# W2 loaded by halves of its rows, and loads, products and splits of a recurrent-layer kernel placed anew

## What was changed

W2 is loaded as two halves of its rows, where it was two halves of its columns, and each piece is turned and split accordingly; the two loads go after ring loads 3 and 11 (0 and 9 before). Stage 2 loads 7 t in two parts, where it was 11; stage 3 keeps 14. The places of `nat` loads, sums, products and low parts are new. PE turns the unit matrix 16, 8, 6, 8 and 12 times ahead of units 11, 26, 73, 102 and 141, where it did so 8 times ahead of unit 348. The last 38 units (24 before) take three banks where the others take five.

```diff
 STAGES = (
-    (0, 0, 6, 0, (6, 16), (0,), (0, 1, 1, 1, 1, 3, 5, 5, 5, 6, 15, 17, 17, 17), "keep"),
-    (0, 4, 7, 0, (6, 16), (1,), (1, 1, 2, 2, 2, 4, 4, 5, 8, 10, 10, 10, 11, 13, 15), "last"),
-    (4, 0, 7, 11, (16, 27), (2, 0), (0, 5, 5, 5, 6, 6, 11, 16, 17, 21, 21, 21, 21, 26, 26), "keep"),
-    (4, 4, 7, 14, (13, 30), (0, 2), (5, 6, 9, 11, 15, 17, 17, 23, 23, 27), "last"),
+    (0, 0, 6, 0, (11, 15), (0,), (0, 3, 3, 3, 3, 3, 3, 4, 8, 10, 12, 12, 15), "keep"),
+    (0, 4, 7, 0, (8, 16), (2,), (0, 2, 2, 4, 4, 4, 4, 4, 6, 6, 8, 14, 14, 14, 15), "last"),
+    (4, 0, 7, 7, (13, 23), (3, 0), (3, 3, 3, 3, 3, 5, 8, 13, 15, 15, 18, 22, 23, 23), "keep"),
+    (4, 4, 7, 14, (14, 30), (2, 1), (1, 1, 4, 4, 12, 14, 15, 18, 21, 23, 25, 29), "last"),
 )
 SPREAD = (
-    (1, 3, 53, 104),
-    (2, 0, 102, 92),
-    (2, 29, 90, 13),
-    (2, 80, 118, 21),
-    (3, 1, 24, 37),
-    (3, 26, 77, 38),
-    (3, 77, 116, 36),
-    (3, 84, 114, 1),
-    (3, 92, 131, 10),
+    (1, 2, 62, 104),
+    (2, 3, 104, 107),
+    (2, 39, 104, 21),
+    (2, 62, 100, 2),
+    (3, 0, 24, 28),
+    (3, 20, 83, 37),
+    (3, 68, 130, 40),
+    (3, 58, 88, 2),
+    (3, 101, 123, 11),
 )
-FILL = {348: 8}
+FILL = {11: 16, 26: 8, 73: 6, 102: 8, 141: 12}
...
-    NARROW = 24
+    NARROW = 38
...
-    W2_LOADS = (0, 9)
-    w2_v = W2.rearrange("(j p) s -> p j s", p=P)
+    W2_LOADS = (3, 11)
+    w2_v = W2.rearrange("(h j p) s -> h p j s", p=P, j=JT)
...
-        SETS.update({32 + q: EARLY + q for q in range(SETN - EARLY)})
+        SETS.update({35 + q: EARLY + q for q in range(SETN - EARLY)})
...
-        W2S = {7 + 3 * m if m < SC else 41 + 3 * (m - SC): m for m in range(OH * SC)}
+        W2S = {12 + 3 * m if m < SC else 51 + 3 * (m - SC): m for m in range(OH * SC)}
...
-                        sp.dma_start(w2_half, w2_v[:, :, :BANK]).then_inc(w2_loaded[0], 16)
+                        sp.dma_start(y[:, :, :], w2_v[0]).then_inc(w2_loaded[0], 16)
...
-                        sp.dma_start(w2_half, w2_v[:, :, BANK:]).then_inc(w2_loaded[1], 16)
+                        sp.dma_start(y[:, :, :], w2_v[1]).then_inc(w2_loaded[1], 16)
...
-                n, c, oh = w2_piece(m)
-                if m % SC == 0:
+                n, c = divmod(m, SC)
+                if c == 0:
...
-                    mm = pe.transpose(pbank[m % 2][:, j * P:(j + 1) * P],
-                                      w2_half[:, oh * JT + j, c % NC * P:(c % NC + 1) * P], ident[:, :])
+                    mm = pe.transpose(pbank[m % 2][:, j * P:(j + 1) * P], y[:, j, c * P:(c + 1) * P], ident[:, :])
...
-                    if i == LAST and p < NC:
-
-                        u = part_end(LAST) + max(0, p - NC + 2)
                     lows.setdefault(u, []).append((i, p))
```

More of the change, by code:

```diff
@@ L223, in rec_kernel @@
         block = ctx.enter_context(nc.Block())
[L226 to L231, removed]
         def out_half(n):
@@ L507, in split_w2 @@
             def split_w2(m):
-                _, c, oh = w2_piece(m)
-                cols = slice(oh * BANK, (oh + 1) * BANK)
+                n, c = divmod(m, SC)
+                cols = slice(n * BANK, (n + 1) * BANK)
                 dve.wait_ge(w_hi_ready, m + 1)
@@ L579, in high_w2 @@
             def high_w2(m):
-                _, c, oh = w2_piece(m)
+                n, c = divmod(m, SC)
                 act.wait_ge(w2_turned, m + 1)
-                nc.scalar.copy(w_hi[:, c, oh * BANK:(oh + 1) * BANK], pbank[m % 2][:, :]).then_inc(w_hi_ready, 1)
+                nc.scalar.copy(w_hi[:, c, n * BANK:(n + 1) * BANK], pbank[m % 2][:, :]).then_inc(w_hi_ready, 1)
             act.wait_ge(b2_loaded, 32)
```

## The program it belongs to

```python
B, T, S = 1024, 24, 1024          # all float32
h = sigmoid(einsum('bts,st->bs', x, W1) + b1)     # x [B,T,S], W1 [S,T]
y = h @ W2.T + b2                                 # W2 [S,S], y [B,S]
```

## Baseline

| | us |
|---|---|
| median of 3 runs | 306.35 |
| profiled execution, its own time | 305.98 |
| its span | 304.2 |
| PE busy | 256.7 (84%) |
| VectorE (DVE) busy | 246.7 (81%) |
| GpSimd (POOL) busy | 240.0 (79%) |
| ScalarE (ACT) busy | 57.1 (19%) |
| mean granted TensorE clock | 0.961 |

### Its profile

One profiled execution on the slowest core, in us unless ns is written; L12 is line 12 of the kernel. 1 busy time (PEld: TensorE's weight loads), 2 busy tenths in 40 slices (PEclk: granted clock), 3 DMA queues, 4 the chain that ended last, 5 costly groups with the idle time before them and its releaser, 6 DMA issues.

```text
span 304.2 us, 4878 instructions
## 1 busy us (share of the span) xinstructions
PE 256.7 (84%) x1697; PEld 217.3 (71%) x1697; DVE 246.7 (81%) x464; ACT 57.1 (19%) x99; POOL 240.0 (79%) x109
## 2 busy tenths in 40 slices
PE   0809687898198999999789779998999989899995
PEld 0709577787094878888678658886888868788684
DVE  0306979899588968878999969999998989899953
ACT  4103213422016100010060000040151010500130
POOL 2599999305799999999993999999993997989500
PEclk9978979999789999999799979999999999999999
DMA  7999999999999999999999999999999999999103
GB/s 229 392 387 386 386 387 386 386 387 387 387 387 386 385 387 385 387 386 386 386 386 386 387 396 387 397 381 388 387 386 403 388 387 386 386 387 363 63 34 138
DMA packets 56411, 109.47 MB, mean 360 GB/s; under 512 B 3642, under 2 KB 3650, under 8 KB 56388
## 3 DMA queue, kind: packets, MB, share of 16 engines
q1 hardware_dynamic: 55792, 107.06, 95.8%
q10 hardware_dynamic: 596, 2.11, 1.7%
HBM read 104.97 MB, written 4.19 MB: 359 GB/s over the span
## 4 chain that ended last, share of the span: by engine, by line
PE 39%; POOL 23%; DMA 19%; issue 11%; DVE 3%; ACT 2%; SPq 1%; POOLq 1%; DVEq 0%; ACTq 0%
PE xbank L368 20%; PE pbank L467 14%; POOL nat L680 12%; POOL nat L672 11%; DMA ring<-in_r_x 11%; DMA nat<-in_r_x 8%; PE pbank L420 2%; PE xbank L420 2%; DVE acc L504 2%; ACT hbank L625 1%; POOLq L167 1%; PE pbank L457 1%; DVE h_lo L519 1%; ACT h_hi L620 1%; SPq L327 1%
## 5 line engine op out<-in xcount | busy, mean ns | idle before, releaser
L504 DVE SCALAR_TENSOR_TENSOR acc<-xbank,w,acc 128x256 f32<-128x256 f32 (+1 forms) x360 | 197.3, 597 | 29.6 <-PE xbank L368 25.5
L368 PE MATMUL xbank<-ident,ring 128*128 128x128 f32 x1104 | 175.8, 282 | 32.4 <-DMA ring<-in_r_x 27.2
L368 PEld LDWEIGHTS xbank<-ident,ring 128*128 128x128 f32 x1104 | 139.7, 145 | 63.2 <-DVE acc L504 17.4
L672 POOL TENSOR_TENSOR nat<-nat,w1all 128x1024 f32<-128x1024 f32 x54 | 128.1, 2378 | 36.3 <-DMA nat<-in_r_x 32.9
L680 POOL TENSOR_TENSOR nat<-nat 128x1024 f32<-128x1024 f32 x46 | 109.4, 2378 | 3.6
L467 PE MATMUL pbank<-w_hi,h_hi 128*128 128x512 f32 x112 | 52.1, 465 | 1.1 <-DVE y L538 0.9
L467 PE MATMUL pbank<-w_lo,h_hi 128*128 128x512 f32 x112 | 50.4, 450 | 0.0
L467 PE MATMUL pbank<-w_hi,h_lo 128*128 128x512 f32 x112 | 45.9, 455 | 0.0
L620 ACT ACTIVATE h_hi<-acc,b1col 128x256 fp32r<-128x256 f32 (+1 forms) x24 | 13.7, 572 | 81.5 <-DVE acc L504 81.4
L607 ACT COPY y<-pbank 128x512 f32<-128x512 f32 x16 | 9.4, 586 | 80.4 <-PE pbank L467 80.3
L467 PEld LDWEIGHTS pbank<-w_hi,h_hi 128*128 128x128 f32 x112 | 21.5, 192 | 2.5 <-ACT h_hi L620 1.3
(11 more groups left out here) (37 smaller groups left out, 94.5 us busy)
## 6 DMA issues: line engine op xcount, KB each, us to landing
ring<-in_r_x SPq DMA_DIRECT2D x44, 1024.0 KB, 12.9
nat<-in_r_x SPq DMA_DIRECT2D x54, 512.0 KB, 11.9
ring<-in_r_x SPq DMA_DIRECT2D x50, 512.0 KB, 11.7
y<-in_L_rec_W SPq DMA_DIRECT2D x2, 2048.0 KB, 11.5
out_y<-y ACTq DMA_DIRECT2D x4, 512.0 KB, 6.3
out_y<-y SPq DMA_DIRECT2D x8, 256.0 KB, 2.1
w<-in_L_rec_W SPq DMA_DIRECT2D x1, 96.0 KB, 2.5
nat<-in_L_rec_b ACTq DMA_DIRECT2D x3, 4.0 KB
```

Source lines behind the costliest of these rows:

```text
L368: mm = pe.transpose(xbank[xbank_of(u)][:, a * P:(a + 1) * P], tile, ident[:, :])
L504: nc.vector.scalar_tensor_tensor(out=total, in0=bank, scalar=weight, in1=total, op0=ALU.mult, op1=ALU.add).then_inc(unit_added, 1)
L672: nc.gpsimd.tensor_tensor(slot, slot, row, ALU.mult).then_inc(nat_weighed, 1)
```

## Measured

The kernel needs nearly the same time, 0.26% less.

The kernel took 305.6 us (median of 20 runs, 304.95 to 306.0) where the kernel before took 306.39 (median of 20): a ratio of 0.9974, interval 0.9968 to 0.998, or 0.79 us less. The profiled execution after took 305.5 us, with a span of 303.7. The one before took 305.98, which is 0.41 under its median, so the two traces show only 0.5 of the 0.79 us.

The account below looks back on a forecast made before the run. The prediction took the kernel as bound by its loads, then a fixed ending. Ending terms +0.6 - 1.6 - 0.3 gave -1.3 us, of which 1.0 was credited: 305.4 us, range 304.5 to 306.7.

Parts of the forecast that it names:

- the whole gain of 1.0 in the ending: Last 20 us: later sum +0.6, fewer units -1.6, one add -0.3, sum -1.3; 1.0 credited because the banks' turnover limits it.
- The bytes stay the same, so the loads end where they did: Load stream: about 387 GB/s from the second slice to about 283 us, its end expected unchanged.
- The delay of the last sum: Ending, GpSimd: last partial load lands two 512 KB loads before 284, so the sum ends at 286.1, 0.6 us later.
- Fewer units behind the sum: Ending, PE: eight units instead of twelve follow the last sum, at VectorE's 0.41 each, 1.6 us less.
- An add of 0.68 out of the final stretch: Ending: one add of 0.68 leaves the final stretch, some of it on the path, counted as 0.3 us less.
- The tail itself: After the ending's turns: 48 products at about 0.23, one pair of adds of 1.37 and the store, unchanged.
- The unit-matrix turns: Stages 0 and 1: they fill PE's waits and may lift the granted clock; counted as nothing, since loads set the pace.
- The stream running dry: Load queue: denser places make it wait, about 1.5 us once, giving 307.0; slower by over 0.2% had chance 0.14.

## Review

### Why the prediction was right, and where its sum was not

The kernel went from 306.39 to 305.6 us. **The main cause of that is two things of like size: runs of 4 KB in W2's two loads, worth about 0.5 us in the new kernel, and a new order of the last loads and turns, worth about 0.4 us in the old one.** With all else as in the new kernel, loading W2's rows in runs of 2 KB (four loads of 1 MB) took 306.06, and loading W2 by halves of its columns (two loads of 2 MB, runs of 2 KB) 306.11. With the new ending alone the old kernel took 305.85 beside 306.23, and with the new ending and W2 by rows 305.67 beside 306.23: a ratio of 0.9979 against the 0.9974 of the whole change. The two sizes don't simply add up. In the old kernel W2 by rows gave 0.1 to 0.3 us, not clear of noise, and in the new kernel the ending is worth 1.4 us.

- **Forecast and measure.** The forecast was 305.4 (range 304.5 to 306.7), faster most likely; the time lies in the range and the direction held. But the forecast put the whole gain of 1.0 in the ending, and in the old kernel the ending alone gave 0.4. That the total came within 0.2 us is in part luck: a gain that the forecast had put at nothing made up for most of what the ending lacked.
- **"The bytes stay the same, so the loads end where they did" failed.** Half of W2's rows is one run of 4 KB per row, half of its columns is runs of 2 KB: 1024 packets fewer when by rows (55324 against 56348 with the columns put back). In the two stretches with these loads the stream moved 398 GB/s, and 387 and 385 with the columns put back. Against 387 that is 220 KB, so what follows landed about 0.57 us earlier. GpSimd waited for the last part that it sums, so the gain reached the end: with the columns put back its last sum ended 0.84 us later (287.24 against 286.40) and the tail's products began 0.83 later, in the two profiled executions, and the median time was 0.51 longer.
- **The delay of the last sum was mis-sized.** The last partial load, which GpSimd sums, goes two places later. The forecast had it land at 281.3 and put GpSimd's last sum 0.6 us later. In the old kernel with the new ending alone GpSimd began on that part at 281.85, after waiting for it, and its sum came 1.14 later than before (286.68 against 285.54); in the new kernel, whose stream was ahead, it came 0.86 later.
- **Fewer units behind the sum: right in size.** PE turns eight units (128 columns by 256 rows each) after the sum where it turned twelve. The forecast was 4 x 0.41 = 1.6 us less; the time from the sum to the tail's first product fell from 4.25 to 2.79 us, 1.46 less. With the measured delay it leaves 1.46 - 1.14 = 0.3 us for the ending alone, as the trace of that kernel shows (289.46 against 289.79).
- **An add of 0.68 out of the final stretch, counted as 0.3 us: it did not happen.** One add of that length stood just before the tail in both kernels, at 289.45 and at 289.19.
- **The tail itself unchanged: right to 0.1 us.** From the first tail product to the first add it took 9.16 us before and 9.27 after. Two pairs of adds of 1.37 follow in both kernels, where the forecast named one; that changes nothing in the difference.
- **The unit-matrix turns count for nothing: right.** Without any turns the new kernel took 305.57 (ratio 0.9977), although its granted clock fell from 0.96 to 0.91 between 100 and 140 us and from 1.00 to 0.96 between 140 and 180. The trace agrees: in the new kernel PE was busy for only 1.08 of the 5 us from 25 to 30, and its granted clock was 0.53 there and 0.50 in the next 5 us.
- **The stream running dry** (307.0), the strongest way to the other side, did not come about: no slice between the second and the thirty-sixth is under 381 GB/s.
- **The ending depends on the rest of the schedule.** With the old ending the new kernel took 307.04, 1.4 us more: PE ran out of work that didn't need the last sum, stood still for 1.82 us, and then had twelve units to turn. In the old kernel PE had a backlog there and waited 0.39. The new schedule has less backlog at the end, so the same ending costs more in it.

On why longer runs move faster: the Trainium skill, "DMA: Bandwidth & Descriptors", section "Why small descriptors are slow (HBM only)", tells of a fixed overhead of about three cycles for each packet, with 32 bytes moved in a beat. Worked out from that page's figures, as an estimate, 2 KB is 64 + 3 cycles and 4 KB is 128 + 3, so 4 KB would be 2.3% faster, 0.25 us on W2's 4.19 MB (10.8 us at 387 GB/s). The direction agrees with the trace; the measured gain is about double, 0.57 us by the stretches and 0.46 to 0.55 by the times, and the measurement decides. That the length of the runs does it is shown; which overhead it saves is not, as no run here takes it apart.

### What to carry to other kernels

When the DMA engines are full from start to end, "same bytes" is not "same time": look at how long each contiguous run is, and take the half of a matrix that keeps its rows whole. At the end of such a kernel ask of the last partial result both when it comes and how much in-order work is left behind it, and give the engine enough work that does not need it; moving the last load later can pay if more units go ahead of the wait than the delay costs. Turns that only raise TensorE's clock brought nothing here, where the loads set the pace. And measure such a part in the schedule that it will stand in: the same ending was worth 0.4 us in the old schedule and 1.4 us in the new one.

### What the runs showed that was not expected

- The same loads, issued at the same places, moved at 398 GB/s with 4 KB runs and at 385 to 388 GB/s with 2 KB runs. The stretches hold other loads too. If those kept 387 GB/s and the whole of a W2 load fell into its stretch (an estimate), W2's own 2.10 MB of the 3.98 MB took 10 - 1.88 / 0.387 = 5.1 us, about 410 GB/s. x, with 2 KB runs, is 100.7 MB of this kernel; a form with longer runs for x was not tried.
- W2 by rows gave less in the old kernel than in the new one. In the old kernel the first of its loads is issued at 2.34 us, and rows alone gave 0.26 us by the medians and 0.12 by the ratio (interval around no change), and 0.18 to 0.25 on top of the new ending. In the new kernel it is issued at 13.73 us, and the form is worth about 0.5. In the one profiled execution of the old kernel with rows alone the first 10 us moved at 249 GB/s; with the new ending as well they moved at 263, where the old kernel has 270 and the new one 267. So the start explains it at most in part; the rest is open. The new kernel with the second load alone by rows, or with the first at its old place, was not tried.
